# A gated cross-attention and switch-head kernel: keys in chunks of 128, 128 and 119, and another order of the opening's loads

### Which function is being tuned?

```python
# B=32 batches, S=112 queries, S2=375 keys, E=256, 16 heads of D=16; all float32
def xattn(v, k, q, mask, ...):            # v = k = ctx, q = layernorm(x)
    qh, kh, vh = split(q @ wq + bq), split(k @ wk + bk), split(v @ wv + bv)
    logits = einsum('bhqd,bhkd->bhqk', qh, kh) / sqrt(D) + mask * -1e9
    out = einsum('bhqk,bhkd->bhqd', softmax(logits), vh)
    return join(out) @ wo + bo

x = x + tanh(g_xattn[0]) * xattn(ctx, ctx, layernorm(x), mask, ...)   # first half
x = x + tanh(g_ffn[0]) * ffn(layernorm(x), Wq, Wk, Wv, Ws, Wd, Wo)    # second half: top-2 expert attention
```

### What was edited?

The key chunks become 128, 128 and 119; the chunk size KP is 128 in every tile, the context's third chunk is cleared once and its last nine rows stay zero, and the nine added columns of the shifted scores are set once to -3.0e38. A context load is two DMAs. In the opening, `prepare` issues only what the first two batches need, in another order; the second half's weights are issued at the start of `cross`, ahead of the first exchange; the loads of contexts 2 and 3 come after the exchange of batches 0 and 1, each behind its own. x is loaded four batches at a time, one load behind each of the first seven exchanges of the loop.

```diff
+def load_ctx(sp, z, c, rows, p):
+    full = (z.KC - 1) * P
+    sp.dma_start(c.ctx_in[:, p, 0:z.KC - 1, :], rows[0:full].rearrange("(k p) e -> p k e", p=P)).then_inc(c.ctx_loaded[p], 16)
+    sp.dma_start(c.ctx_in[0:z.KL, p, z.KC - 1, :], rows[full:z.S2]).then_inc(c.ctx_loaded[p], 16)
...
-        self.KC, self.KP = 3, self.S2 // 3
+        self.KC, self.KP = -(-self.S2 // P), P
+        self.KL = self.S2 - (self.KC - 1) * P
...
 # prepare, sync engine (after biases, wk and wq, gates, bo, bv, mask; wv and wo were issued behind wq)
-            for b in range(2):
-                sp.dma_start(c.ctx_in[:, b, :, :], d.ctx[b].rearrange("(k p) e -> p k e", p=z.KP)).then_inc(c.ctx_loaded[b], 16)
-                if b == 0:
-                    sp.dma_start(c.X[0:S, 0:z.GX, :], d.x[0:z.GX].rearrange("b s e -> s b e")).then_inc(c.x_loaded[0], 16)
-            (the loads of wq2, wk2, wv2, ws, wd, wo2)
+            sp.wait_ge(c.ctx_cleared, 1)
+            load_ctx(sp, z, c, d.ctx[0], 0)
+            sp.dma_start(c.X[0:S, 0:z.GX, :], d.x[0:z.GX].rearrange("b s e -> s b e")).then_inc(c.x_loaded[0], 16)
+            for dst, src in ((c.wv, d.wv), (c.wo, d.wo)):
+                sp.dma_start(dst[:, :, :], square(src)).then_inc(c.vo_loaded, 16)
+            load_ctx(sp, z, c, d.ctx[1], 1)
...
 # prepare, GpSimd and VectorE
+            pool.memset(c.ctx_in[:, :, z.KC - 1, :], 0.0).then_inc(c.ctx_cleared, 1)
-            dve.wait_ge(small_loaded, 16 * SMALL)
+            dve.wait_ge(bias_loaded, 16 * 2)
-            dve.wait_ge(vo_loaded, 16 * 2)
...
 # cross
-        ctxT = sb("ctxT", [P, 2, EC, S2])
+        ctxT = sb("ctxT", [P, 2, EC, SK])                 # SK = KC * KP = 384
-        shifted = sb("shifted", [S, 2, G, S2])
+        shifted = sb("shifted", [S, 2, G, SK])
+            pool.memset(shifted[:, :, :, S2:SK], LEAST)
...
 # cross, sync engine
+            (the loads of wq2, wk2, wv2, ws, wd, wo2)
             for b in range(2):
+                exchange(b, b, 0)
                 sp.wait_ge(ctxT_ready, b + 1)
                 load(b + 2, b)
-            for b in range(2):
-                exchange(b, b, 0)
-            sp.wait_ge(wt_ready, len(turns))
-            for g in range(z.GX, B, z.GX):
-                sp.dma_start(c.X[0:S, g:g + z.GX, :], d.x[g:g + z.GX].rearrange("b s e -> s b e")).then_inc(c.x_loaded[1], 16)
             def body(b, p, i, load_next=True):
 ...
                 exchange(b + 2, p, i + 1)
+                if b + 1 < B // z.GX:
+                    load_x(b + 1)
...
 # cross, TensorE and ScalarE
+            pe.wait_ge(c.vo_loaded, 16 * 2)                # ahead of values(0, 0)
-                act.activation(ctxT[:, p, :, :], bank_ab[:, :, 0:S2], ACT.Copy).then_inc(ctxT_copied, 1)
+                act.activation(ctxT[:, p, :, :], bank_ab[:, :, 0:SK], ACT.Copy).then_inc(ctxT_copied, 1)
```

More of the change, by code:

```diff
@@ L60, in __init__ @@
         self.M2 = self.H2 * self.D2 // P
-        assert self.KC * self.KP == self.S2 and self.KP <= P and self.B % 4 == 0
+        assert 0 < self.KL <= P and self.B % 4 == 0
 def prepare(nc, z, d, c):
     B, S, E, EC = z.B, z.S, z.E, z.EC
-    SMALL = 7
+    SMALL = 5
     with ExitStack() as ctx:
@@ L78, in prepare @@
         psum_bias = ctx.enter_context(nc.psum_tensor("p_bias", [P, 2, EC], F32))
-        small_loaded, qk_loaded, vo_loaded = sem("small_loaded"), sem("qk_loaded"), sem("vo_loaded")
+        bias_loaded, small_loaded, qk_loaded = sem("bias_loaded"), sem("small_loaded"), sem("qk_loaded")
         zeroed, consts_ready = sem("zeroed"), sem("consts_ready")
@@ L88, in _ @@
             for n, src in enumerate((d.bq, d.bk)):
-                sp.dma_start(bias_in[:, n, :], row(src)).then_inc(small_loaded, 16)
-            for dst, src, loaded in ((wk_nat, d.wk, qk_loaded), (wq_nat, d.wq, qk_loaded), (c.wv, d.wv, vo_loaded), (c.wo, d.wo, vo_loaded)):
-                sp.dma_start(dst[:, :, :], src.rearrange("(e p) n -> p e n", p=P)).then_inc(loaded, 16)
+                sp.dma_start(bias_in[:, n, :], row(src)).then_inc(bias_loaded, 16)
+            square = lambda w: w.rearrange("(e p) n -> p e n", p=P)
+            for dst, src in ((wk_nat, d.wk), (wq_nat, d.wq)):
+                sp.dma_start(dst[:, :, :], square(src)).then_inc(qk_loaded, 16)
             sp.dma_start(gates_in[:, 0:1], row(d.g_xattn).to_broadcast([S, 1])).then_inc(small_loaded, 16)
@@ L145, in _ @@
                                 src[:, :, :].rearrange("p e (h d) -> p e d h", h=z.H)).then_inc(permuted, 1)
-            dve.wait_ge(small_loaded, 16 * SMALL)
+            dve.wait_ge(bias_loaded, 16 * 2)
             dve.tensor_copy(bias_row[:, :, :].rearrange("a n (d h) -> a n d h", h=z.H),
                             bias_in[:, :, :].rearrange("a n (h d) -> a n d h", h=z.H)).then_inc(permuted, 1)
+            dve.wait_ge(small_loaded, 16 * SMALL)
             dve.tensor_scalar(c.maskb[:, :], c.maskb[:, :], MASK_SCALE, None, ALU.mult).then_inc(bias_done, 1)
@@ L190, in cross @@
     NG = H // G
-    X_LOADS = B // z.GX - 1
     STACK_LOADS = 16 * 2 * len(STACKED)
@@ L198, in cross @@
         ctx_in, ctx_loaded = c.ctx_in, c.ctx_loaded
-        ctxT = sb("ctxT", [P, 2, EC, S2])
+        SK = KC * KP
+        ctxT = sb("ctxT", [P, 2, EC, SK])
         k32, k_rest = sb("k32", [P, EC, S2]), sb("k_rest", [P, EC, S2])
@@ L258, in load @@
             def load(b, p):
-                sp.dma_start(ctx_in[:, p, :, :], flat(d.ctx[bass.ds(b, 1)]).rearrange("(k p) e -> p k e", p=KP)).then_inc(ctx_loaded[p], 16)
+                load_ctx(sp, z, c, flat(d.ctx[bass.ds(b, 1)]), p)
             def exchange(b, p, i):
@@ L278, in exchange, with load_x @@
                                  q_dram[bass.ds(b, 1), first:first + n].rearrange("a q (d h) s -> (a q d) (h s)", h=H)).then_inc(stack_loaded[p], 16)
+            def load_x(g):
+                if g == 1:
+                    sp.wait_ge(wt_ready, len(turns))
+                first = g * z.GX
+                sp.dma_start(c.X[0:S, first:first + z.GX, :], d.x[first:first + z.GX].rearrange("b s e -> s b e")).then_inc(c.x_loaded[g], 16)
+            rows = lambda w: w.rearrange("h d c -> (h d) c").rearrange("(m p) c -> p m c", p=P)
+            for load_no, (dst, src) in enumerate(((c.wq_in, d.wq2), (c.wk_in, d.wk2), (c.wv_in, d.wv2))):
+                sp.dma_start(dst[:, :, :], rows(src)).then_inc(c.weights_loaded[load_no], 16)
+            sp.dma_start(c.wg_in[:, 0, :], d.ws.rearrange("h e c -> (h e) c")).then_inc(c.weights_loaded[3], 16)
+            sp.dma_start(c.wg_in[:, 1, :], d.wd.rearrange("h e c -> (h e) c")).then_inc(c.weights_loaded[3], 16)
+            for f in range(EC):
+                sp.dma_start(c.wo_in[:, f, :, :], d.wo2[:, f * P:(f + 1) * P, :].rearrange("e f d -> f e d")).then_inc(c.weights_loaded[3], 16)
             for b in range(2):
+                exchange(b, b, 0)
                 sp.wait_ge(ctxT_ready, b + 1)
                 load(b + 2, b)
-            for b in range(2):
-                exchange(b, b, 0)
-            sp.wait_ge(wt_ready, len(turns))
-            for g in range(z.GX, B, z.GX):
-                sp.dma_start(c.X[0:S, g:g + z.GX, :], d.x[g:g + z.GX].rearrange("b s e -> s b e")).then_inc(c.x_loaded[1], 16)
             def body(b, p, i, load_next=True):
@@ L306, in transposes @@
             def transposes(b, i, p):
-                pe.wait_ge(ctx_loaded[p], 16 * i + 16)
+                pe.wait_ge(ctx_loaded[p], 32 * i + 32)
                 start = isinstance(b, int) and b < 2
@@ L323, in keys @@
                 for e in range(EC):
-                    last = nc.tensor.matmul(bank_ab[:, t, 0:S2], c.wk[:, e, t * P:(t + 1) * P], ctxT[:, p, e, :],
+                    last = nc.tensor.matmul(bank_ab[:, t, 0:S2], c.wk[:, e, t * P:(t + 1) * P], ctxT[:, p, e, 0:S2],
                                             start=(e == 0), stop=(e == EC - 1))
@@ L643, in moments_of @@
             def moments_of(b):
+                if b % z.GX == 0:
+                    dve.wait_ge(c.x_loaded[b // z.GX], 16)
                 xb = c.X[0:S, bass.ds(b, 1), :].rearrange("s a e -> s (a e)")
@@ L700, in body @@
                     value_copy(b + 1, 1 - p, 1)
-                if second:
-                    dve.wait_ge(c.x_loaded[1], 16 * X_LOADS)
-            dve.wait_ge(c.x_loaded[0], 16)
             def copy_weights(*numbers):
@@ L736, in shift @@
                     wait_all(pool, v_set, (scores_read, H * b + h + 1), *free)
-                    pool.tensor_scalar(shifted[:, g % 2, j, :], raw[:, g % 2, j, :], -1.0, neg_max[:, g % 2, j:j + 1],
+                    pool.tensor_scalar(shifted[:, g % 2, j, 0:S2], raw[:, g % 2, j, :], -1.0, neg_max[:, g % 2, j:j + 1],
                                        ALU.mult, ALU.add).then_inc(shift_done, 1)
@@ L1427, in flamingo_kernel @@
             c.ctx_loaded = [inner.enter_context(nc.semaphore(f"ctx_loaded{i}")) for i in range(2)]
```

(4 more changed lines are left out.)

### What does the profiler show before the change?

One profiled execution on the slowest core, in us unless ns is written; L12 is line 12 of the kernel. 1 busy time (PEld: TensorE's weight loads), 2 busy tenths in 40 slices (PEclk: granted clock), 3 DMA queues, 4 the chain that ended last, 5 costly groups with the idle time before them and its releaser, 6 DMA issues. The chain is left out here.

```text
span 1371.8 us, 40321 instructions
## 1 busy us (share of the span) xinstructions
PE 1272.9 (93%) x15928; PEld 1043.4 (76%) x15928; DVE 859.3 (63%) x2455; ACT 612.8 (45%) x1353; POOL 549.2 (40%) x821
## 2 busy tenths in 40 slices
PE   1699999999999999999964899999999999999996
PEld 1577888888788888888742788888888888888884
DVE  1366766666667666766634576667766677666651
ACT  0355555555555555556321334344343443434430
POOL 1266666666666666676510112212122121222211
PEclk9799999999999999999988899999999999999997
DMA  6697677767776776686402465566655666656663
GB/s 189 144 227 176 162 165 170 167 160 172 165 159 162 183 159 158 162 182 148 98 1 49 104 155 144 140 139 144 145 146 138 144 137 147 149 134 143 149 139 84
DMA packets 262385, 200.20 MB, mean 146 GB/s; under 512 B 195319, under 2 KB 243254, under 8 KB 258102
## 3 DMA queue, kind: packets, MB, share of 16 engines
q1 hardware_dynamic: 262198, 197.63, 61.9%
HBM read 125.49 MB, written 72.11 MB: 144 GB/s over the span
## 5 line engine op out<-in xcount | busy, mean ns | idle before, releaser
L737 POOL TENSOR_SCALAR shifted<-raw,neg_max 112x375 f32<-112x375 f32 x512 | 303.7, 601 | 214.2 <-DVE neg_max L629 153.5
L629 DVE CUSTOM_DVE_ANT_0 raw<-bank_s,maskb 112x375 f32<-112x375 f32 x512 | 269.1, 545 | 136.6 <-issue 91.7
L548 ACT ACTIVATE probsT<-bank_t 125x448 f32<-125x448 f32 x384 | 181.1, 547 | 172.8 <-PE bank_t L366 172.8
L366 PEld LDWEIGHTS bank_t<-ident,shifted 112*125 112x125 f32 x1536 | 182.6, 189 | 20.8 <-POOL shifted L737 19.8
L366 PE MATMUL bank_t<-ident,shifted 112*125 112x112 f32 x1536 | 191.1, 274 | 3.4 <-POOL shifted L737 3.4
L357 PE MATMUL bank_s<-K_stack,Q_stack 128*112 128x375 bf16 x512 | 155.0, 335 | 10.2 <-DMA Q_stack<-q_dram 6.1
L1289 DVE TENSOR_REDUCE max<-bank_s 112x4 f32<-112x448 f32 x128 | 78.8, 616 | 97.1 <-PE bank_s L1026 97.1
L1372 POOL TENSOR_TENSOR mix_bd<-pm_te,tok 128x448 f32<-128x448 f32 x32 | 30.7, 959 | 208.7 <-DMA pm_te<-pm_dram 208.7
L978 PE MATMUL bank_ab<-xnT,wq2T 128*128 128x224 f32 x512 | 110.1, 358 | 2.3 <-ACT qT L1157 1.9
L978 PE MATMUL bank_ab<-xnT,wk2T 128*128 128x224 f32 x512 | 109.7, 357 | 2.5 <-ACT kT L1165 1.9
L1361 POOL TENSOR_SCALAR var_eps<-moments 112x1 f32<-112x1 f32 x32 | 7.1, 222 | 259.2 <-DVE moments L1238 259.2
(11 more groups left out here) (133 smaller groups left out, 2237.3 us busy)
## 6 DMA issues: line engine op xcount, KB each, us to landing
K_stack<-k_dram SPq DMA_DIRECT2D x64, 562.5 KB, 7.5
k_dram<-k_parts SPq DMA_DIRECT2D x32, 562.5 KB, 5.4
att_dram<-att_q SPq DMA_DIRECT2D x32, 511.0 KB, 4.0
att_th<-att_dram SPq DMA_DIRECT2D x32, 511.0 KB, 4.2
v_dram<-mv SPq DMA_DIRECT2D x32, 455.0 KB, 6.0
v<-v_dram SPq DMA_DIRECT2D x32, 455.0 KB, 3.9
ctx_in<-in_ctx_dram SPq DMA_DIRECT2D x32, 375.0 KB
K_stack<-k_dram SPq DMA_DIRECT2D x32, 375.0 KB, 9.4
```

The lines of the kernel that those rows point to most:

```text
L366: last = nc.tensor.transpose(bank_t[0:KP, k, j * S:(j + 1) * S], shifted[:, g % 2, j, k * KP:(k + 1) * KP], c.ident[0:S, 0:S])
L548: act.activation(probsT[:, g % 2, k, :], bank_t[0:KP, k, 0:G * S], ACT.Exp).then_inc(exp_done, 1)
L629: dve.tensor_tensor_reduce(raw[:, g % 2, j, :], bank_s[h % 2][0:S, 0:S2], c.maskb[:, :], -1.0, -LEAST, ALU.add, ALU.min, neg_max[:, g % 2, ...
L737: pool.tensor_scalar(shifted[:, g % 2, j, :], raw[:, g % 2, j, :], -1.0, neg_max[:, g % 2, j:j + 1], ALU.mult, ALU.add).then_inc(shift_don ...
```

### How fast was the old version?

| | |
|---|---|
| time, median of 3 | 1375.72 us |
| profiled execution: time / span | 1373.55 us / 1371.8 us |
| granted TensorE clock, mean | 0.974 of full speed |
| PE busy | 1272.9 us (93%), 15928 matmuls |
| PE weight load busy | 1043.4 us (76%) |
| DVE / ACT / POOL busy | 859.3 / 612.8 / 549.2 us |
| PE busy in 0 to 20 us, 20 to 40 us, 40 to 60 us | 0.55, 11.32, 11.67 us |
| PE busy in 90 to 650 us | 556.33 of 560 us, clock 1.00 |
| DMA share in 0 to 20, 20 to 40, 40 to 60, 60 to 90 us | 0.65, 0.53, 0.72, 1.01 |
| DMA queue, whole span | 61.9% of 16 engines, 197.63 MB |

### What was expected?

The prediction took the sync engine's issuing to bound the opening and PE the steady first half; 14 + 2 + 13 = 29 us less gave 1347 us, 8 times in 10 within 1335 to 1362 us.

### Faster or slower?

The kernel now needs 2.6% less time.

The changed kernel takes 1340.91 us (median of 4 runs, 1339.63 to 1342.57) against 1376.78 us of the kernel before, measured beside it (median of 4). The ratio is 0.9741 with a 95% interval of 0.9724 to 0.9758: 35.9 us less. The profiled execution has a span of 1338.6 us, 33.2 us less than before.

A forecast was written before the change was run, and what follows sets the result against it.

The forecast's parts named there:

- 14 us in the opening: Opening up to the first scores: PE starts near 13 us instead of 27.35, and 14 us are gained.
- 2 us from loading x in sets: First batches: spreading the burst of x gives perhaps 2 us more.
- 13 us from transposes of full width: Steady first half: wider transposes save 20 us in 32 batches, of which 13 us are counted after waits.
- The entry into the block: Start of the first half: 15.5 us of weight issues move away, split contexts cost about 1 us, PE starts near 13 us.
- The stretch from there to the first scores: From PE's first transpose to the first scores, 34.1 us: expected to shrink little or not at all.
- The width: Score transposes in the steady first half: 95 ns each instead of 108, so 48 transposes save 0.62 us a batch.
- The prediction's condition: Score transposes: the saving of 0.62 us a batch holds if the full width of 128 stationary columns makes the difference.
- the step that failed: Steady first half: the last transposes of a group wait for GpSimd's shifted scores, leaving 13 us of 20.

### Why the prediction held in its sum, and where it missed

The prediction was 1347 us, 29 us less, within 1335 to 1362; measured were 1340.91 us and 35.9 us less. It added three terms: 14 us in the opening, 2 us from loading x in sets, 13 us from transposes of full width. In the profiled executions, which differ by 33.2 us, the stretch up to the first scores gave 19.1 us and the rest of the first half 14.1, so the opening is the term that came out too small.

**The main cause, stated outright.** Two things make the gain. The first half starts its scores 19.2 us earlier (61.41 to 42.26 us). The larger part, 16.0 us, is the new order of the loads: the second half's weights are no longer issued ahead of the first half's block, and the first exchange no longer stands behind the loads of contexts 2 and 3. That order alone, with x in sets and chunks of 125, took 0.9877 of the time before (17 us less). The other 3.2 us came only with the chunks of 128. And a batch takes 19.42 us instead of 19.78, since the score transposes, with 128 stationary columns instead of 125, load them in 141 ns instead of 189; that width alone in the kernel before took 0.9927 of its time (10 us less).

**The entry into the block: the number was right, in part by luck.** The prediction took the 15.5 us of the weights' issues off the first transpose, added 1 us for the split contexts and came near 13 us; it came at 12.02. But with only the weights moved it came at 15.96 instead of 27.35, 11.4 us less and not 15.5: the mask arrived at 12.93 us and held the end of `prepare`, and the context landed later still. Two waits that the prediction did not name stood close behind the one that it took away. The rest came from what it gave no price: the mask is issued earlier, and what `prepare` still issues was through at 9.06 us in the changed kernel, so the mask's arrival at 10.95 ended the block.

**The stretch from there to the first scores: the term that was too small.** It was to shrink little or not at all, because the weights are still issued ahead of the first exchange. It shrank by 3.8 us. The first exchange now starts at once when its keys are ready (24.85 and 24.88 us), where it started 1.9 us late before (39.82 and 41.72), behind the loads of contexts 2 and 3, and the stacked keys could be asked for 4.78 us after their store instead of 7.75 before and 9.35 with only the weights moved, where the loads of contexts 2 and 3 still stood ahead. The order behind the start was worth nearly as much as the start: moving the weights alone brought the first scores forward by 9.0 us, the rest of the new order by 7.0 more, and the chunks of 128 by 3.2.

**Loading x in sets: about the right size, not told from nothing by itself.** The slow early batch lost its 1.5 us, but by itself this part took 0.9991 of the time before (0.9980 to 1.0002), which neither shows the 2 us of the prediction nor excludes them. With the wider transposes alone that batch took 25.3 us, 5.9 over a steady one: PE waited 3.19 us for its queries beside the burst, and then worked for 6 us at a granted clock of 0.51. In the changed kernel, which loads x in sets, the batch took 19.42 us. This is a likely reason why the parts measured alone (0.73% and 1.23%) add up to less than the whole (2.59%); the 3.2 us that neither of them had in the opening are another.

**The width: the saving was right, and it stood on two transposes.** The prediction read 95 ns for each against 108 with 125 columns; twelve in a row now take 1.15 us, 96 ns each, and four groups save 0.60 us a batch, where 0.62 were forecast. The run that widened only these transposes, from uneven starts, excludes alignment and padding. The prediction's condition, the full width, is more than the traces bear: in the kernel before, float32 transposes with 112 stationary columns loaded them in 134 ns, as quickly as those with 128 (141 to 149), and only 125 columns took 189. What is shown is that 125 is slow, and not that 128 is special. The Trainium skill, page "TensorE: Matmul & The Clock Gate", section "Weight-path perf modes — Fast Weight Load (FWL) and DoubleRow", says that a fast weight load is on when there are 128 weights and the type is not FP32. Nothing here shows that what was gained is that mode: the transposes are float32, they gained (189 to 141 ns) while float32 matmuls stayed (187 to 190), and 112 columns were quick too. Where the rule and the measurement differ, the measurement decides.

**Who eats part of it: the step that failed.** The prediction gave a third of the gain back to transposes waiting for GpSimd's shifted scores. The size was fair: of 0.60 us a batch, 0.36 came through, 11 us where 13 were counted. The cause was another. PE's wait for GpSimd stayed at 0.47 us a batch, while the scores' wait for VectorE, which must have read a bank before the next scores are written into it, grew from 0.33 to 0.67 us. With VectorE's operation cut from 545 to 466 ns (75 of the 375 keys left out) that wait fell to 0.29 us, the one for GpSimd only to 0.41, and the batch to 19.10 us. So the step that failed is the one that named the wait, and the 13 us came near their mark by luck.

**What stays open.** With the new order but chunks of 125 the first scores came 3.2 us later than in the changed kernel. Cutting the context's loads there so that none writes 125 partitions took back 1.6 us, and writing 125 and 3 partitions instead of 128 in the changed kernel lost 2.5 us (and 0.5% of the time, with intervals that overlap). Each is read from one execution, and another variant of the order with chunks of 125 had its first scores 3.0 us later at the same ratio of times. So the width of the transfers is likely a part of it and not shown to be the cause. Why 125 stationary columns load slowly is open as well.

### What carries over to other kernels?

Before a block boundary, issue only what the block ahead needs at once: in the kernel before, PE's start followed the sync engine's last issue, and the loads of a later stage go behind the boundary, and behind the first exchange where they can wait. When a wait is taken away, read what arrives next behind it: here the mask and the context kept 4 of the 15.5 us. Where TensorE transposes float32 with 125 stationary columns, give it 128, even if the last columns are never read, and compare the weight loads of the other widths in the same trace first. When an engine's work in a loop is cut, look for the engine that feeds its next instruction: four tenths of this gain did not come through while the wait for VectorE doubled, and in the trace before the change that wait stands as one of 0.33 us a batch.

### What did the runs show of the hardware?

The weight load of a float32 transpose fell from 189 to 141 ns between 125 and 128 stationary columns, with 112 rows, and that of a float32 matmul did not fall (187 and 190 ns). It is not a matter of more columns or fewer: in the kernel before, the float32 transposes of the heads, with 112 stationary columns, loaded theirs in 134 ns, and those of the context, with 128, in 141:

```profile
L316 PEld LDWEIGHTS bank_ab<-ident,ctx_in 125*128 125x128 f32 x168 | 19.9, 141 | 0.6
L388 PEld LDWEIGHTS bank_ab<-ident,headsT 128*112 128x112 f32 x116 | 11.8, 134 | 5.0 <-ACT k L519 5.0
```

Of the widths that float32 transposes have in the steady first half, 112, 125 and 128, only 125 is slow; 126 and 127 were not tried.

While transfers that write 125 partitions stood in the queue of the opening, the mean busy share of the DMA engines was low. Each line is 12 to 16 us of the opening (start:end, length, busy of PE, PEld, DVE, ACT, POOL, granted clock, DMA share, GB/s). The new order with chunks of 125:

```profile
12.00:16.00 4.00, 1.51 (x6) 1.12 (x6) 0.20 (x1) 0.20 (x1) 1.94 (x2) 1.00 0.47 138
```

The same with the context cut into 112 and 13 partitions and the value bias in 128:

```profile
12.00:16.00 4.00, 2.04 (x7) 1.62 (x8) 1.26 (x6) 0.90 (x2) 2.69 (x2) 1.00 1.00 250
```

The changed kernel:

```profile
12.00:16.00 4.00, 3.08 (x9) 2.12 (x10) 0.74 (x3) 0.81 (x1) 3.74 (x10) 1.00 1.04 302
```

The changed kernel with its full chunks in 125 and 3 partitions:

```profile
12.00:16.00 4.00, 1.72 (x7) 1.32 (x8) 0.61 (x2) 0.81 (x1) 2.80 (x4) 1.00 0.80 220
```

The share of 0.47 and 138 GB/s becomes 1.00 and 250 when the same context is cut the other way. The stretches are not alike in all else, since the second half's weights are issued from 14.07 us in the first kernel and from 12.93 in the second. The Trainium skill, page "DMA: Bandwidth & Descriptors", section "Why a DMA increments its semaphore by 16 and not by 1", puts a transfer on the largest number of engines up to 16 that divides the slowest dimension of both its sides, which comes to 5 for 125 and 16 for 112 or 128. These shares agree with it in direction; no run here counts the engines.
